# Layer 1's rows of keys and values without columns of ones, 512 and 256 numbers; VectorE copies each step's weights beside the weighed rows

### What is the reference?

```python
def _L1_gnn_ref(h, src, dst, Wk, bk, Wq, bq, Wv, bv, Wa, ba, rel_att, rel_msg, rel_pri, skip):
    ...
    DK = D_OUT // H
    n = h.shape[0]
    sqrt_dk = math.sqrt(DK)
    k = (h @ Wk.T + bk).reshape(n, H, DK)
    q = (h @ Wq.T + bq).reshape(n, H, DK)
    v = (h @ Wv.T + bv).reshape(n, H, DK)
    k = jnp.einsum('nhd,hde->nhe', k, rel_att)
    v = jnp.einsum('nhd,hde->nhe', v, rel_msg)
    score = jnp.einsum('ehd,ehd->eh', q[dst], k[src]) * rel_pri / sqrt_dk
    m = jax.ops.segment_max(score, dst, num_segments=n)
    ex = jnp.exp(score - m[dst])
    z = jax.ops.segment_sum(ex, dst, num_segments=n)
    attn = ex / z[dst]
    agg = jax.ops.segment_sum(v[src] * attn[:, :, None], dst, num_segments=n)
    ...
```

### Which lines change?

The rows written by `project1` and stored in `v_d` lose the 8 ones: 512 numbers a node, 256 in a value row. The bias of the values is added in one instruction for two tiles instead of two. In `edge_sum` the weighed rows keep 264 columns; the weighing fills 32 of each 33, and VectorE fills the 33rd with a copy of the weights (16 numbers in each partition) in every step, a quad ahead and between its additions. For this it reads the pack table for all four steps of a quad, and the separate table of every fourth entry, with its transfer, goes. TensorE waits for one semaphore more in each step.

```diff
@@ -976,7 +976,7 @@
 
 H1 = D // HEAD
 VW = H1 * (HEAD + 1)
-KV = D + VW
+KV = 2 * D
 EP = 128
 ETILES = 784
 CHUNKS, CHUNK_TILES = 16, 49
@@ -1258,12 +1258,11 @@
 
     hold = G["hold"]
     turns, more = SUMS // SUM_TURN, QUAD - 1
-    sems = dict(table=0, target=0, apart=0, hot=0, weighted=0, weighted_v=0, summed=0, added=0, cleared=0,
+    sems = dict(table=0, target=0, apart=0, hot=0, weighted=0, weighted_v=0, copied=0, summed=0, added=0, cleared=0,
                 **{f"in{k}": 0 for k in range(SUM_SLOTS)})
     with phase(nc, "sum1", sems) as (block, s, sb, ps):
-        rows, wr = (sb(n, [EP, SUM_SLOTS, PACK, VW]) for n in ("rows", "wr"))
+        rows, wr = sb("rows", [EP, SUM_SLOTS, PACK, D]), sb("wr", [EP, SUM_SLOTS, PACK, VW])
         apart, hot = sb("apart", [EP, 4, 2 * PACK, TP]), sb("hot", [EP, SUM_SLOTS, PACK, TP])
-        fourth = sb("fourth", [1, SUM_BLOCKS * 128 // QUAD], I32)
         pack, tile = (sb(n, [1, SUMS + QUAD], I32) for n in ("pack", "tile"))
         target = sb("target", [EP, PACK, SUMS])
         sums = ps("sums", SUM_SLOTS)
@@ -1275,13 +1274,18 @@
 
             return not isinstance(j, int) or at(j, u) >= n
 
-        def packed(t):
-            return t.rearrange("p k (h e) -> p (k h) e", e=HEAD + 1)
+        def packed(t, width):
+            return t.rearrange("p k (h e) -> p (k h) e", e=width)
+
+        def weights_at(c):
+            return weights[:, bass.ds(c, PACK), :].rearrange("p k h -> p (k h)").unsqueeze(2)
 
         def weigh(eng, u, c):
-            w = weights[:, bass.ds(c, PACK), :].rearrange("p k h -> p (k h)")
-            return eng.tensor_tensor(packed(wr[:, u % SUM_SLOTS]), packed(rows[:, u % SUM_SLOTS]),
-                                     w.unsqueeze(2).to_broadcast([EP, PACK * H1, HEAD + 1]), ALU.mult)
+            return eng.tensor_tensor(packed(wr[:, u % SUM_SLOTS], HEAD + 1)[:, :, 0:HEAD], packed(rows[:, u % SUM_SLOTS], HEAD),
+                                     weights_at(c).to_broadcast([EP, PACK * H1, HEAD]), ALU.mult)
+
+        def copy_weights(v, u, c):
+            return v.tensor_copy(packed(wr[:, u % SUM_SLOTS], HEAD + 1)[:, :, HEAD:HEAD + 1], weights_at(c))
 
         def wait_for_rows(eng, j, u, how):
             how(eng, s[f"in{u % SUM_SLOTS}"], 16 * (SUM_TURN // SUM_SLOTS * j + u // SUM_SLOTS) + 16)
@@ -1311,13 +1315,10 @@
         @block.sync
         def _(sp):
             regs = [sp.alloc_register(f"sum_in{i}") for i in range(QUAD)]
-            sp.dma_start(fourth[:].rearrange("a (k g) -> a k g", k=SUM_BLOCKS),
-                         G["sum_packs"].rearrange("(a k) (g u) -> a k g u", a=1, u=QUAD)[:, :, :, more],
-                         allow_slow_non_contiguous=True).then_inc(s["table"], 16)
             for row, table in ((pack, G["sum_packs"]), (tile, G["sum_tiles"])):
                 sp.dma_start(row[:], table.rearrange("(a k) p -> a (k p)", a=1)[:, 0:SUMS + QUAD]).then_inc(s["table"], 16)
             sp.dma_start(target[:], G["sum_targets"][:, :, 0:SUMS]).then_inc(s["target"], 16)
-            sp.wait_ge(s["table"], 48)
+            sp.wait_ge(s["table"], 32)
 
             def loads(j):
                 for u in range(SUM_TURN):
@@ -1343,7 +1344,7 @@
                     if later(j, u, SUM_SLOTS):
                         hold(pool, s["summed"], at(j, u) - SUM_SLOTS + 1)
                     weigh(pool, u, c[u % QUAD]).then_inc(s["weighted"], 1)
-            pool.wait_ge(s["table"], 48)
+            pool.wait_ge(s["table"], 32)
             turned(pool, weights_of)
 
         @block.scalar
@@ -1381,6 +1382,7 @@
                     if u % 2 == 0:
                         pe.wait_ge(s["hot"], SUM_TURN // 2 * j + u // 2 + 1)
                     wait_weighed(pe, j, u, plain)
+                    pe.wait_ge(s["copied"], at(j, u) + 1)
                     if later(j, u, SUM_SLOTS):
                         pe.wait_ge(s["added"], at(j, u) - SUM_SLOTS + 1)
                     for k in range(PACK):
@@ -1392,7 +1394,7 @@
         @block.vector
         def _(v):
             n_regs = [v.alloc_register(f"sum_n{i}") for i in range(QUAD)]
-            c_regs = [v.alloc_register(f"sum_w{i}") for i in range(2)]
+            c_regs = [v.alloc_register(f"sum_w{i}") for i in range(QUAD)]
             quads = SUM_TURN // QUAD
 
             def fetch(regs, row, first):
@@ -1411,33 +1413,38 @@
                 a = tile_of(acc, n)
                 v.tensor_tensor(a, a, sums[0:TP, u % SUM_SLOTS, 0:VW], ALU.add).then_inc(s["added"], 1)
 
-            def weigh_fourth(j, u, c):
-                wait_for_rows(v, j, u, plain)
+            def prepare(j, u, c):
+
                 if later(j, u, SUM_SLOTS):
                     v.wait_ge(s["summed"], at(j, u) - SUM_SLOTS + 1)
-                weigh(v, u, c).then_inc(s["weighted_v"], 1)
-
-            v.wait_ge(s["table"], 48)
-            fetch(c_regs, fourth, 0)
+                copy_weights(v, u, c).then_inc(s["copied"], 1)
+                if u % QUAD == more:
+                    wait_for_rows(v, j, u, plain)
+                    weigh(v, u, c).then_inc(s["weighted_v"], 1)
+
+            v.wait_ge(s["table"], 32)
+            fetch(c_regs, pack, 0)
             fetch(n_regs, tile, 0)
-            weigh_fourth(0, more, held_in(c_regs[0], ETILES - PACK))
+            for u in range(QUAD):
+                prepare(0, u, held_in(c_regs[u], ETILES - PACK))
+            fetch(c_regs, pack, QUAD)
 
             def sums_of(j):
 
                 final = isinstance(j, int) and j == turns - 1
                 for i in range(quads):
                     n = [held_in(r, NT - 1) for r in n_regs]
-                    ahead = i + 1
-                    if not (final and ahead >= quads):
-                        u = QUAD * ahead + more
-                        c = held_in(c_regs[ahead % 2], ETILES - PACK)
-                        weigh_fourth(j + u // SUM_TURN, u % SUM_TURN, c)
-                        if ahead % 2:
-                            fetch(c_regs, fourth, quads * j + ahead + 1)
-                    for u in range(QUAD):
-                        add(j, QUAD * i + u, n[u])
-                    if not (final and i == quads - 1):
+                    ending = final and i == quads - 1
+                    if not ending:
+                        c = [held_in(r, ETILES - PACK) for r in c_regs]
+                    for k in range(QUAD):
+                        if not ending:
+                            u = QUAD * (i + 1) + k
+                            prepare(j + u // SUM_TURN, u % SUM_TURN, c[k])
+                        add(j, QUAD * i + k, n[k])
+                    if not ending:
                         fetch(n_regs, tile, at(j, QUAD * (i + 1)))
+                        fetch(c_regs, pack, at(j, QUAD * (i + 2)))
             turned(v, sums_of)
 
 
@@ -2192,9 +2199,6 @@
         @block.vector
         def _(v):
             v.memset(MV[:, :, :, MW:MW + 1], 1.0)
-            for b in range(2):
-                for t in range(2):
-                    v.memset(kv[:, b, t, D:KV].rearrange("p (h e) -> p h e", h=H1)[:, :, HEAD:HEAD + 1], 1.0)
             v.memset(kmax[:], -BIG).then_inc(s["kmax"], 1)
 
             def main(p, b):
@@ -2206,11 +2210,8 @@
                 v.tensor_tensor(kv[:, b, :, 0:D], of_pair(kp), L.bk[:].unsqueeze(1).to_broadcast([TP, 2, D]), ALU.add
                                 ).then_inc(s["k_read"], 1)
                 v.wait_ge(s["v_ps"], p + 1)
-                for t in range(2):
-                    last = v.tensor_tensor(kv[:, b, t, D:KV].rearrange("p (h e) -> p h e", h=H1)[:, :, 0:HEAD],
-                                           vp[0:TP, 0, t * D:(t + 1) * D].rearrange("p (h e) -> p h e", h=H1),
-                                           L.bv[:].rearrange("p (h e) -> p h e", h=H1), ALU.add)
-                last.then_inc(s["v_read"], 1)
+                v.tensor_tensor(kv[:, b, :, D:KV], of_pair(vp), L.bv[:].unsqueeze(1).to_broadcast([TP, 2, D]), ALU.add
+                                ).then_inc(s["v_read"], 1)
                 v.wait_ge(s["m_read"], p + 2)
                 v.wait_ge(s["kmax"], p + 1)
                 v.tensor_tensor(kmax[:], kmax[:], pair_of(MK, p), ALU.max).then_inc(s["kmax"], 1)
@@ -2634,7 +2635,7 @@
 
     dram = G["dram"]
     kv_d = dram("kv1_d", [NODES, KV])
-    v_d = dram("v1_tiles_d", [PLACES, EP, VW])
+    v_d = dram("v1_tiles_d", [PLACES, EP, D])
     with ExitStack() as ctx:
         T["n"], T["e"] = (ctx.enter_context(nc.sbuf_tensor("step_" + n, [1, STEP_COLS], I32)) for n in ("n", "e"))
         sum_tables(nc, G, T)
```

### What does the profiler show before the change?

How to read it: one execution, slowest core, us unless ns; L and a number is a source line. 1 busy time by engine, 2 the same in 40 slices (tenths; PEclk the granted TensorE clock), 3 DMA queues, 4 the chain that set the end, 5 groups by cost and what they waited for, 6 DMA issues and landing times. The chain is left out here.

```text
span 6246.2 us, 121838 instructions
## 1 busy us (share of the span) xinstructions
PE 5227.9 (84%) x23976; PEld 4142.6 (66%) x23977; DVE 3719.3 (60%) x11434; ACT 2592.2 (42%) x6633; POOL 2909.2 (47%) x2298
## 2 busy tenths in 40 slices
PE   1879998899988999889987895977777774999797
PEld 1668887788876888778875674844444443777446
DVE  4846665566655666544437343467777777676573
ACT  2535555455553555534431341122222224995121
POOL 1414444244433444245554000057777772988552
PEclk8989999999999999999999997988888886999898
DMA  7636665366644566356655001269999994994001
GB/s 206 129 81 119 120 121 101 84 121 119 119 92 91 120 120 120 72 114 125 128 99 164 10 0 25 71 215 314 316 318 316 314 317 134 280 271 139 7 1 46
DMA packets 693650, 883.54 MB, mean 141 GB/s; under 512 B 90855, under 2 KB 592631, under 8 KB 692078
## 3 DMA queue, kind: packets, MB, share of 16 engines
q1 hardware_dynamic: 502574, 533.68, 28.1%
q0 software_dynamic: 189600, 334.91, 27.4%
q10 hardware_dynamic: 1312, 13.16, 0.5%
HBM read 590.79 MB, written 290.68 MB: 141 GB/s over the span
## 5 line engine op out<-in xcount | busy, mean ns | idle before, releaser
L1705 POOL DMA_INDIRECT edge_sums<-both_e_comb,both_e_sidx x600 | 956.3, 1594 | 1315.8 <-ACT both_e_comb L1753 758.8
L2282 POOL DMA_INDIRECT scores_rows<-kv_d,scores_idx x832 | 805.5, 968 | 532.9 <-ACT scores_idx L1250 293.2
L2336 PE MATMUL scores_qe_ps<-Q,scores_hotT 125*128 x1664 | 690.6, 505 | 271.2 <-DVE scores_prod L2349 251.5
L2336 PEld LDWEIGHTS scores_qe_ps<-Q,scores_hotT 125*128 125x128 f32 x1664 | 308.6, 231 | 477.1 <-issue 463.5
L785 PE MATMUL both_hid_ps<-both_hbT,m_W 128*128 128x250 f32 x2400 | 613.5, 378 | 6.6 <-ACT both_hbT L683 6.6
L807 PE MATMUL both_ff_ps<-m_W,both_gelu 128*125 128x256 f32 x2400 | 616.4, 379 | 0.4
L1705 POOL DMA_INDIRECT edge_sums<-last_e_comb,last_e_sidx x200 | 318.7, 1594 | 360.4 <-ACT last_e_comb L1753 188.8
L2349 DVE TENSOR_TENSOR scores_prod<-scores_rows,scores_qe_ps 128x256 f32<-128x256 f32 x832 | 349.4, 420 | 192.5 <-DMA scores_rows<-kv_d,scores_idx 159.8
L807 PEld LDWEIGHTS both_ff_ps<-m_W,both_gelu 128*125 128x125 f32 x2400 | 425.6, 187 | 53.4 <-ACT both_gelu L707 1.6
L2306 ACT COPY scores_hotT<-scores_turned_ps 125x128 f32<-125x128 f32 x832 | 220.5, 265 | 574.9 <-PE scores_qe_ps L2336 555.7
L1283 POOL TENSOR_TENSOR sum_wr<-sum_rows,MK_SC 128x528 f32<-128x528 f32 x330 | 390.4, 1212 | 147.0 <-DMA sum_rows<-v_tiles_d 118.0
(11 more groups left out here) (650 smaller groups left out, 11184.1 us busy)
## 6 DMA issues: line engine op xcount, KB each, us to landing
sum_rows<-v_tiles_d SPq DMA_DIRECT2D x440, 264.0 KB, 3.5
v_tiles_d<-scores_rows SPq DMA_DIRECT2D x832, 132.0 KB
both_e_rows<-xn_d SPq DMA_DIRECT2D x600, 128.0 KB, 4.5
both_e_srow<-src_steps SPq DMA_DIRECT2D x75, 512.0 KB, 6.3
last_e_rows<-xn_d SPq DMA_DIRECT2D x200, 128.0 KB, 4.7
both_qin<-q_d SPq DMA_DIRECT2D x75, 250.0 KB
q_d<-both_q SPq DMA_DIRECT2D x75, 250.0 KB
scores_rows<-kv_d,scores_idx POOLq DMA_INDIRECT x832
```

Of the source, the lines that this page charges most:

```text
L1705: pool.indirect_dma_start(self.acc[u % REPLICAS], bass.IndirectOffsetOnAxis(ap=self.sidx[:, b, u:u + 1], axis=0), self.comb[:, b % self.de ...
L2282: pool.indirect_dma_start(rows[:, u, :], None, kv_d, bass.IndirectOffsetOnAxis(ap=idx[:, u // 4, u % 4:u % 4 + 1], axis=0)).then_inc(ring[ ...
L2336: pe.matmul(qe[:, u % 4, 0:D], hotT[:, u % 2, :], tile_of(Q, n[u % 4]), start=True, stop=True).then_inc(s["q_ps"], 1)
```

### How long did it take before?

| | before |
|---|---|
| median of 3 runs | 6260.31 us (6257.9 to 6260.82) |
| profiled execution, its own time | 6247.93 us |
| its span in the trace | 6246.2 us |
| PE busy over the span | 5227.9 us (84%) |
| DVE busy | 3719.3 us (60%) |
| POOL busy | 2909.2 us (47%) |
| ACT busy | 2592.2 us (42%) |
| bytes moved | 883.54 MB |

### What happened to the run time?

Run time went up by 0.72%.

The kernel became slower: 6303.59 us (median of 4 runs, 6296.02 to 6311.39) beside 6259.1 us for the kernel before (median of 4 runs too). The ratio is 1.0072, with a 95% interval from 1.0056 to 1.0088, so about 45 us more. The profiled execution took 6298.5 us with a span of 6296.7 us, 50.5 us more than the span of before.

A forecast was written before the change was run, and what follows sets the result against it. Transfers were taken to bound the edge scores, TensorE and VectorE together the edge sums. Terms: -25 us fewer bytes, +16 edge sums, -2 bias addition and table transfer, sum -11, so 6249 us, range 6212 to 6292.

The forecast's parts named there:

- The copies: Edge sums: four added VectorE copies a quad, each at most 161 ns, three fitting into the 0.21 us between additions.
- VectorE's slack: Edge sums: VectorE has some 0.2 us of slack in a quad of 4.0 us.
- The second fetch of table entries: Edge sums: a second fetch of four table entries adds about 0.3 us a quad.
- Fewer bytes in the edge scores: Edge scores: transfers bind and a step moves 2.0% less; 21 us off at an unchanged rate, 25 taken.
- The narrower weighing: Edge sums: weighing 3% fewer numbers reduces the added 22 us to 16 us.
- The bias addition and the table transfer: One bias addition fewer and the dropped table transfer together give about 2 us less.
- The strongest way to slower: Edge sums: fetches, copies and semaphores don't hide, 0.8 us more a quad, 6301 us; slower by over 0.2%: chance 0.27.

### Why was the prediction wrong?

The prediction was 6249 us, "no difference or slightly faster", in a range from 6212 to 6292 us; the changed kernel took 6303.59 us beside 6259.1 us before. The main cause: VectorE's small copies waited for GpSimd's instructions, 756 ns in the median instead of 161, which cost the edge sums 72 us; the new order of VectorE's work gave 28 us there, and the 25 us forecast for fewer bytes did not come. The steps are judged here one by one, the one that decided first.

**The copies: the step that decided.** It put each of the four copies of 16 numbers in a quad of steps at 161 ns at most, after another small VectorE instruction, with three hidden between additions. The 84 of the 440 that met no GpSimd weighing do take 166 to 184 ns. But in the changed kernel their median is 756 ns: while GpSimd multiplies rows by weights, a copy lasts until GpSimd's instruction ends (all 318 copies of over 250 ns end 34 to 43 ns after that end). Over 432 copies that is 255.7 us of VectorE's time instead of about 432 x 0.17 = 73 us. VectorE became the engine that sets the pace (457 us busy of 483 in that stage). Its own weighing comes late by that, so the loads, issued in order and waiting for a slot freed by that weighing, come late, and GpSimd starts its next three steps late too (118 us idle, for 42 before). The load queue's waits for VectorE's weighing, 5300 to 5700 us, before and after:

```profile
SPq L110 <- DVE sum_wr L1283: 60.2, 85, 1.5
```

```profile
SPq L110 <- DVE sum_wr L1284: 87.9, 91, 1.8
```

The cause was isolated by one edit: the same 16 numbers brought to the same place by a tensor_reduce over one number each, with the number, order and waits of the instructions unchanged, took 175 ns in the median and never over 188, and the kernel was 0.5% faster than the kernel before (6212.66 beside 6241.08 us) instead of 0.7% slower. The stage went from 479 to 407 us. With the rows of before, and copies to a spare buffer that nothing reads, the kernel took 6306.71 us, and with reductions in their place 6210.45 us, so the loss doesn't need the narrow rows. The lock on the shared port is the Trainium skill's account ("SBUF — State Buffer", "Who interferes with whom"); the runs show its effects, that the copy waits and the reduction does not.

**VectorE's slack.** The prediction gave VectorE 0.2 us of slack in a quad of 4.0 us, because it counted as slack only the idle time that ended with TensorE. That was too little: the reductions put 4 x 0.175 = 0.70 us more into each quad and cost 8 us in the whole kernel beside no such instructions (6212.66 and 6204.74 us). The copies' 4 x 592 ns = 2.4 us a quad was more than there was.

**The warning was in the trace of before.** VectorE's weighing already took 1116 ns in the mean before, and 708 ns at best:

```profile
L1283 DVE TENSOR_TENSOR sum_wr<-sum_rows,MK_SC x110: 708/1118/1631, 5279.2 to 5704.8; 128x528 f32<-128x528 f32 x110
```

The two of the 110 that overlapped no GpSimd weighing took 709 and 710 ns, the others 1118 ns in the mean. The prediction used the mean and did not ask which other VectorE instructions would meet GpSimd. The 161 ns came from the edge scores, where GpSimd runs gathers and not multiplications.

**The second fetch of table entries and the new order: forecast as a cost, found as a gain.** 0.3 us more in a quad was the estimate for the fetch, and the weighing's new place behind the third addition was no term of the sum. Measured, VectorE idles 8.8 us in all ahead of 432 copies. The order is worth about 30 us: with the rows of before and reductions that nothing reads, the kernel took 6210.45 beside 6242.85 us. VectorE's idle time ahead of its work fell from 127 to 58 us, with 68 us of reductions in between, and TensorE was busy all through. The small instructions are not what gains: with none, and the sums of the weights left out, the kernel took 6204.74 beside 6241.08 us. VectorE idled 0.2 us ahead of its weighings there, for 54.8 before, of which 40.7 were issue. Whether the weighing's place or that of the fetches, which moved with it, brings the gain, no run tells. The changed kernel had this gain too, and the copies took it back with 72 us.

**Fewer bytes in the edge scores: 21 to 25 us forecast, none found.** The step took a DMA share of 0.98 for the limit. The stage took 1063 us before and 1067 after; 1063 with the narrow rows of the change and reductions in the edge sums; 1059 with the wide rows of before and copies there; and 1087 with half of the values left out, 17% fewer bytes. The rate fell with the bytes, from 314 to 306 and 251 GB/s. What fits all of these is GpSimd: a gather takes 0.963 to 0.997 us in the mean of these runs, and each of the 831 gaps between gathers is 0.303 to 0.317 us. (The prediction read GpSimd's 805 us of 1063 as room, but 254 of the other 258 us are these gaps.) 832 x (0.968 + 0.305) = 1059 us for 1063 measured before, 832 x (0.973 + 0.305) = 1063 for 1067 after, 832 x (0.997 + 0.305) = 1083 for 1087 with half the value bytes. The means differ by a few long gathers: 77 of over 1.0 us before, 81 after, 112 with half the value bytes. Every one of them overlaps a comparison of 0.67 us by VectorE, but no run shows that as their cause. Before and after, the gathers stand in the trace so:

```profile
4599.52 0.95 POOL L2282 DMA_INDIRECT scores_rows<-kv_d,scores_idx  x1 [0.30 <-issue]
4600.77 0.95 POOL L2282 DMA_INDIRECT scores_rows<-kv_d,scores_idx  x1 [0.30 <-DVE scores_prod L2349]
4602.02 0.95 POOL L2282 DMA_INDIRECT scores_rows<-kv_d,scores_idx  x1 [0.30 <-issue]
4603.27 0.95 POOL L2282 DMA_INDIRECT scores_rows<-kv_d,scores_idx  x1 [0.30 <-ACT scores_idx L1250]
```

```profile
4599.93 0.95 POOL L2283 DMA_INDIRECT scores_rows<-kv_d,scores_idx  x1 [0.30 <-issue]
4601.19 0.96 POOL L2283 DMA_INDIRECT scores_rows<-kv_d,scores_idx  x1 [0.31 <-DMA v_tiles_d<-scores_rows]
```

An idle time that has the same length under three names reads as the engine's own. That bytes don't bind is shown by the run with fewer; that GpSimd's issue does is read from the traces and their sums. Six semaphore increments ahead of each gather were carried out beside the gather before and left most gaps at 0.30 us, so no run shows it directly. The stage took 1080 us there, and the 17 us more were idle stretches of GpSimd, most of them where its queue came late. The Trainium skill, "Perfetto Trace Analysis", section "Identifying the Most-Contended Engine", warns of the step that failed here: it calls the occupancy of the 16 DMA engines misleading. This case agrees, with a share of 0.98 and nothing gained by moving less.

**The narrower weighing** was taken as 3% less work. GpSimd's does fall from 1.075 to 1.049 us in the median, but with reductions in place of the copies TensorE sets the pace, and it brings nothing: wide and narrow rows ran at 0.9943 and 0.9954 of the kernel before. Only beside copies that wait did the wide rows cost more, 1.0109 beside 1.0072, in a run that also wrote the copies to another buffer. The 6 us that the prediction took off for it don't follow from its own numbers either: 3% of 1116 ns in 110 quads is 4 us.

**The bias addition and the table transfer, 2 us less.** The traces can't show so little: the edge scores began at 4108 us before and at 4113 after, and between 4102 and 4107 in the other three runs with narrow rows.

The sum, by the traces: -28 us for the order (435 to 407 us, with reductions), +72 us for waiting copies (407 to 479), +4 us in the edge scores, +5 us ahead of them and -2 us behind the sums, together 51 us, the difference of the two spans; by the medians it is 45. The strongest way to slower that the prediction named, 6301 us, had nearly the right size by luck. It had fetches, copies and semaphores not hiding, which with reductions did hide, and it still counted 25 us for fewer bytes. Its 0.8 us a quad is also the four semaphores alone; with the copies and the fetch that it names it would be 1.7 us.

### What carries over to other kernels?

Before adding a small VectorE instruction to a stage in which GpSimd computes, look at what VectorE's instructions there show as shortest and as median. Here a weighing took 708 and 1118 ns, the difference was GpSimd, and a copy of 16 numbers waited for an instruction of 1 us. A tensor_reduce over one number moves the same data and didn't wait in any of 880 instances here (154 to 188 ns). Before taking a DMA share near 1 as the limit, look at the idle time of the engine that issues the transfers: here every idle stretch ahead of a gather was the same 0.3 us, and fewer bytes brought nothing.

### What was not expected of the hardware?

- A copy of 16 numbers a partition took up to 1067 ns (1097 with a contiguous destination) beside GpSimd's tensor_tensor, 166 at least; a tensor_reduce of the same numbers 166 to 188 ns.
- When the copies waited, VectorE's weighing fell from 1116 to 694 ns; with reductions it was 1120 ns again. A copy that ends with a GpSimd instruction lets the weighing behind it begin at that border: 66 of the 110 overlapped a GpSimd weighing by under 60 ns or not at all, and 42 began just ahead of one, which then was the one to take longer (37 of GpSimd's took over 1.2 us, up to 1.58). The contention did not vanish, it moved to the cheaper instruction and made it the dear one.
- GpSimd's gather of 128 rows takes 0.95 us in the median, and the next begins 0.30 us later, at 2080 and at 2048 bytes a row, and at 251 to 315 GB/s. Six more semaphore increments of its queue, 78 ns each, left most gaps at that.
